# Ones and zeros in a tile of their own, and the three parts of a feature in neighbouring partitions

## The edit

ONEROW lay over the last PARTS tile; it now has memory behind all of them and holds half a row, so that each copy of ones or zeros into KSTK becomes two. ScalarE's wait for these copies ahead of its first unit is gone. The three products' rows of a feature, 16 partitions apart before, are neighbours now: product p of feature d is in partition 3d + p (plus 64 for odd heads) of both KSTK and QST.

```diff
+HALF = -(-S // 2)
...
-    ONEROW = place(parts_end - 2 * 4 * QB, "ONEROW", [64, S], f32)
+    ONEROW = place(parts_end, "ONEROW", [64, HALF], f32)
...
-                        row = ROWS_APART * odd + 16 * p
+                        row = ROWS_APART * odd
+                        rows = slice(row + p, row + NSTACK, len(PRODUCTS))
                         src = kd[l][part].rearrange("(d h two) n -> d two h n", h=H // 2, two=2)
-                        sp.dma_start(KSTK[row:row + 16, h0 // 2:h1 // 2, :].bitcast(f32),
+                        sp.dma_start(KSTK[rows, h0 // 2:h1 // 2, :].bitcast(f32),
                                      src[:, odd, h0 // 2:h1 // 2, 0:S]).then_inc(loaded, 16)
...
-                        row = ROWS_APART * odd + 16 * p
+                        row = ROWS_APART * odd
+                        rows = slice(row + p, row + NSTACK, len(PRODUCTS))
...
-                        sp.dma_start(QST[row:row + 16, bass.ds(slot * (HG // 2), HG // 2), :].bitcast(f32),
+                        sp.dma_start(QST[rows, bass.ds(slot * (HG // 2), HG // 2), :].bitcast(f32),
...
-                sp.dma_start(KSTK[row:row + NROWS - NSTACK, :, :].bitcast(f32),
-                             ONEROW[32:32 + NROWS - NSTACK, :].unsqueeze(1).to_broadcast(
-                                 [NROWS - NSTACK, H // 2, S])).then_inc(k_loaded, 16)
+                for n0, n1 in ((0, HALF), (HALF, S)):
+                    sp.dma_start(KSTK[row:row + NROWS - NSTACK, :, n0:n1].bitcast(f32),
+                                 ONEROW[32:32 + NROWS - NSTACK, 0:n1 - n0].unsqueeze(1).to_broadcast(
+                                     [NROWS - NSTACK, H // 2, n1 - n0])).then_inc(k_loaded, 16)
...
-                sp.dma_start(KSTK[row:row + 2, :, :].bitcast(f32),
-                             ONEROW[0:2, :].unsqueeze(1).to_broadcast([2, H // 2, S])).then_inc(k_loaded, 16)
+                for n0, n1 in ((0, HALF), (HALF, S)):
+                    sp.dma_start(KSTK[row:row + 2, :, n0:n1].bitcast(f32),
+                                 ONEROW[0:2, 0:n1 - n0].unsqueeze(1).to_broadcast([2, H // 2, n1 - n0])
+                                 ).then_inc(k_loaded, 16)
...
-                        pe.wait_ge(k_loaded, 64 + 96 * (l + 1))
+                        pe.wait_ge(k_loaded, 128 + 96 * (l + 1))
...
-            act.wait_ge(k_loaded, 64)
             unit_parts("k0")
```

## What the kernel has to compute

```python
q = (query @ Wq.T).reshape(B, Nq, h, dh).transpose(0, 2, 1, 3)   # layernorm(x)
k = (key @ Wk.T).reshape(B, Nk, h, dh).transpose(0, 2, 1, 3)     # context
q = _rope(q, qpos)          # layer 0 only
k = _rope(k, kpos)
scores = jnp.einsum('bhqd,bhkd->bhqk', q, k) / jnp.sqrt(jnp.float32(dh))
attn = jax.nn.softmax(scores, axis=-1)
```

## Baseline

| what | before |
|---|---|
| time, median of 3 | 2271.65 us |
| the profiled execution's own time | 2274.39 us |
| span of its profile | 2272.6 us |
| mean granted TensorE clock | 0.919 |
| busy PE / DVE / ACT / POOL | 84% / 70% / 52% / 20% |
| KSTK<-ONEROW, issues | 2 of 700.4 KB, 2 of 100.1 KB |
| KSTK<-k_parts, issues | 6 of 200.1 KB (7.0 us to landing), 6 of 600.4 KB, 6 of 800.5 KB |
| QST<-q_parts, issues | 192 of 64.0 KB |
| x_by_slot<-in_zeros, issue | 1 of 5888.0 KB, 91.4 us to landing |

### Profiler output for the unedited kernel

How to read it: one execution, slowest core, us unless ns; L and a number is a source line. 1 busy time by engine, 2 the same in 40 slices (tenths; PEclk the granted TensorE clock), 3 DMA queues, 4 the chain that set the end, 5 groups by cost and what they waited for, 6 DMA issues and landing times.

```text
span 2272.6 us, 37602 instructions
## 1 busy us (share of the span) xinstructions
PE 1909.4 (84%) x13100; PEld 1149.2 (51%) x13100; DVE 1600.2 (70%) x2300; ACT 1189.5 (52%) x2211; POOL 448.2 (20%) x399
## 2 busy tenths in 40 slices
PE   7568798989898879998889898888888699888880
PEld 3244333333333268886543333333333699788880
DVE  8477688788888055556878878888861665788882
ACT  4204577777777922222057777777777211344440
POOL 0420000000000005542200000000000204355545
PEclk9757899999999979998579999999999799999995
DMA  6695100000000080000300000000002205111113
GB/s 167 198 137 68 28 16 8 16 8 15 8 15 1 6 110 19 28 0 7 97 8 16 8 15 8 15 8 15 8 2 97 73 8 180 33 45 46 46 37 115
DMA packets 68953, 98.79 MB, mean 43 GB/s; under 512 B 10138, under 2 KB 47906, under 8 KB 68706
## 3 DMA queue, kind: packets, MB, share of 16 engines
q1 hardware_dynamic: 65762, 88.74, 16.7%
q0 software_dynamic: 3072, 8.39, 1.1%
HBM read 66.74 MB, written 33.31 MB: 44 GB/s over the span
## 4 chain that ended last, share of the span: by engine, by line
PE 55%; DVE 17%; issue 16%; POOL 6%; ACT 4%; DMA 2%; SPq 0%; DVEq 0%; POOLq 0%; ACTq 0%
PE ps L691 17%; PE ps L727 12%; PE ps L665 9%; DVE MXC L1450 8%; PE ps L827 4%; PE ps L828 4%; PE ps L829 4%; DVE VHH L1687 3%; ACT PR L1030 3%; POOL HL L1294 3%; DVE M L1489 2%; PE ps L680 2%; PE ps L656 2%; DMA KSTK<-k_parts 1%; POOL YG L1343 1%
## 5 line engine op out<-in xcount | busy, mean ns | idle before, releaser
L1030 ACT ACTIVATE PR<-ps 128x512 f32<-128x512 f32 (+1 forms) x1664 | 877.4, 614 | 302.4 <-PE ps L727 302.1
L1450 DVE TENSOR_REDUCE MXC<-ps 128x2 f32<-128x800 f32 (+1 forms) x896 | 842.9, 988 | 152.4 <-PE ps L665 149.5
L665 PE MATMUL ps<-KSTK,QST 62*128 62x400 f32 (+1 forms) x1792 | 404.2, 409 | 113.0 <-DVE MXC L1450 112.9
L727 PE MATMUL ps<-QST,KSTK 64*128 64x512 f32 (+1 forms) x1664 | 472.4, 420 | 14.3 <-issue 7.3
L691 PE MATMUL ps<-PR,VG 128*32 128x512 f32 (+1 forms) x3328 | 451.6, 615 | 15.0 <-ACT PR L1030 9.8
L665 PEld LDWEIGHTS ps<-KSTK,QST 62*128 62x128 f32 x1792 | 194.2, 187 | 402.3 <-DVE MXC L1450 354.3
L727 PEld LDWEIGHTS ps<-QST,KSTK 64*128 64x128 f32 (+1 forms) x1664 | 222.2, 184 | 197.1 <-ACT PR L1030 166.0
L1231 POOL COPY VG<-V 128x768 f32 (+1 forms) x64 | 32.0, 529 | 850.2 <-PE ps L691 850.2
L827 PE MATMUL ps<-VXH,VWH 128*128 128x256 f32 x624 | 177.7, 285 | 9.3 <-DVE VHF L1682 5.1
L828 PE MATMUL ps<-VXL,VWH 128*128 128x256 f32 x624 | 178.3, 286 | 0.0
L829 PE MATMUL ps<-VXH,VWL 128*128 128x256 f32 x624 | 177.8, 285 | 0.0
(11 more groups left out here) (188 smaller groups left out, 2603.9 us busy)
## 6 DMA issues: line engine op xcount, KB each, us to landing
QST<-q_parts SPq DMA_DIRECT2D x192, 64.0 KB
RES<-in_w SPq DMA_DIRECT2D x24, 512.0 KB, 10.1
q_parts<-PARTS SPq DMA_DIRECT2D x16, 512.0 KB, 3.6
k_parts<-PARTS SPq DMA_DIRECT2D x16, 401.0 KB, 3.4
x_by_slot<-in_zeros SPq DMA_DIRECT2D x1, 5888.0 KB, 91.4
XROWS<-x_by_slot SPq DMA_DIRECT2D x23, 256.0 KB, 2.7
y_by_slot<-YROWS SPq DMA_DIRECT2D x23, 256.0 KB, 2.1
KSTK<-k_parts SPq DMA_DIRECT2D x6, 800.5 KB
```

The costliest lines, as they stand in the source:

```text
L665: last = nc.tensor.matmul(ps[:, bank + odd_head, 0:w], QST[row:row + NROWS, kq * (HG // 2) + h, 128 * qt:128 * qt + 128], KSTK[row:row + N ...
L727: nc.tensor.matmul(ps[0:KROWS[j], score_bank(tail, c), :], KSTK[row:row + NROWS + 2, head, 128 * j:128 * j + KROWS[j]], QST[row:row + NROW ...
L1030: nc.scalar.activation(PR[p_slot(u, j, h // 2)][0:rows, h % 2, :], ps[0:rows, score_bank(tail, HG * j + h), :], ACT.Exp, scale=DH ** -0.5) ...
L1450: nc.vector.reduce_max(MXC[:, :, pair, ch], ps[:, bank:bank + 2, 0:MAXCOLS[ch][1]], AX.X).then_inc(row_taken, 1)
```

## On the chip

Change in run time: -0.51%.

The changed kernel takes 2262.27 us (median of 10 runs, 2253.53 to 2266.4) against 2273.03 us for the kernel before (10 runs beside them): the ratio is 0.9949, with a 95% interval of 0.9934 to 0.9963. The change makes the kernel faster by half a per cent, some 11 us (8 to 15 by the interval); 25 us had been forecast, and the time lies just above the range.

What follows compares the result with a forecast made beforehand. Transfers were taken to set the pace ahead of the first attention. 20 us left there, up to 3.99 at the first experts and 1 in layer 1 gave 2271.65 - 25 = 2247 us, range 2236 to 2261 (8 chances in 10).

Steps and rivals of the forecast that it cites:

- spread over 46 partitions the same keys should take about half: Ahead of the first attention: keys of 12 heads, 31.82 us into 16 neighbouring partitions, would take about half that, an estimate.
- Everything up to the fill of zeros comes 11 us earlier: Ahead of the first attention: 7 us from ScalarE's removed wait of 16.36 us, 4 from halved first keys.
- The wide pieces of group 1 lose their wait of 13.22 us as well: Group 1 of the first attention: that wait vanishes too, making 24 us earlier in all.
- Most of the excess is given back: Behind the 5.9 MB fill: it ends near 220, the stall grows to about 12 us, 20 us remain.
- What the fill costs: First attention: fill at about 70 GB/s needs some 84 us; TensorE's stall of 7.28 us grows to about 12.
- Up to 3.99 us: First experts: layer 1's keys free their weights sooner, giving up to 3.99 us.
- A last 1 us from query loads at the start of layer 1: Start of layer 1: query loads give a last 1 us.
- The other side: Key loads: rows three apart move at half the rate, 31.82 us doubles, experts delayed, near 2320 us; slower given 0.03.

## Review

### Why the prediction was right in direction and wrong in size

The main cause of the measured outcome: some 11 us come out, because each half of the change gives about 6 us and no more. With the ones and zeros alone treated anew the kernel took 2269.3 us, with the rows alone placed anew 2269.0 us, against 2275.7 us beside them. The first half takes time out of the stage ahead of the first attention: TensorE's stall there ends 4.3 us earlier, and 3.5 us are left at the first expert. The second makes the loads of keys some 1.25 times as fast (139 for 114 GB/s; with the whole change 143, and the keys of 12 heads take 26.05 us for 31.82) and not twice as fast: the stall ends 3.3 us earlier, and 4.3 us more come from the keys of layer 1, ahead of the first expert. In the whole change the trace is 8.5 us ahead when layer 1's keys are issued and 13.0 us at the first expert, where the forecast counted 20 us, 4 more at the expert and 1 behind it. A fill of 5.9 MB with zeros in the same queue, ahead of the first attention, passes on only a part of what comes earlier.

- **The failed step: "spread over 46 partitions the same keys should take about half".** That the destination throttles the load was right: the same 3.7 MB, loaded by themselves with nothing else changed, moved at 116 to 119 GB/s into neighbouring partitions, 141 into every third, and about 215 to 221 into every second, fourth or eighth. But the number of partitions that a transfer spans is not what counts, and the 31.82 us for the keys of 12 heads became 26.05 and not 16. The Trainium skill (SBUF — State Buffer, section Door 1: The DMA port swizzle) says that four neighbouring partitions and the four 32 further on share one port. By that rule rows 0, 3 and 33 of a load with step 3 meet in one port, against four rows with step 1 and two with step 2, 4 or 8. The runs agree, if a transfer goes at the pace of the port with the most rows: the rates (117, 141, 215) follow the inverse of 4, 3 and 2 within 10%. Without the partitions 32 further on, step 3 would put two rows into a four, as step 2 does, and be as fast; it was not. By the same rule steps 2 and 3 both reach 8 ports, so the number of ports reached does not explain the difference either. An estimate by the fullest port would have been at most 4/3 of 115, or 153 GB/s, instead of 230.
- **"Everything up to the fill of zeros comes 11 us earlier": it was 7.2 us.** ScalarE's removed wait for the ones and zeros was forecast at 7 us, and the first keys were issued 4.9 us earlier. The stores could not start when the first units were cut: SyncE was issuing ones and zeros until 60.3 us, as eight copies take it 21.2 us and four 10.1. The faster first keys and all else gave 2.3 us, where 4 were forecast; with the rows alone placed anew the fill was issued 1.8 us earlier.
- **"The wide pieces of group 1 lose their wait of 13.22 us as well": they still wait 8.16 us.** These are the row maxima that TensorE computes behind the keys of 12 heads. They start 12.25 us earlier, and 24 were forecast. The keys were issued at 109.3 us and those pieces start at 143.7, 34 us later; before it was 40. This is where the mis-sized load of keys costs most of the forecast.
- **"Most of the excess is given back" behind the fill: right in kind.** The stall of TensorE grew from 7.28 to 10.23 us and ended 9.15 us earlier, at 231.38, where 220 had been forecast; 8.5 us of this are left at the end of the attention, where 20 had been counted. The queue ahead of the fill was not empty at its issue, since the keys and queries were moving until about 143 us. With the fill moved behind the first layer's experts, the second group of the attention ends 13.7 us earlier in the kernel before and 16.6 us earlier in the changed one, so the fill takes back 2.9 us of the change (3.8 us by the end of the third group).
- **What the fill costs was read too low.** The prediction took it for the length of TensorE's stall. With the fill moved, the third group of the attention ends 15.3 us earlier without the change and 19.1 us with it, the first expert starts 13.3 and 17.4 us earlier, and the whole kernel takes some 20 us less in both cases, where the stalls are 7.3 and 10.2 us. In the changed kernel TensorE comes out of the stall at half the clock (0.50 granted for the next 10 us), and it does fewer matmuls ahead of it too (82 for 108 in 17 us). How the cost beyond the stall divides between these two stays open, and so does where the last few of the 20 us arise.
- **"Up to 3.99 us" from earlier weights at the first experts: right.** The lead grows from 8.5 us at the issue of layer 1's keys to 13.0 us at the first expert's first matmul, 4.5 us more. TensorE's wait of 3.99 us for the weights is gone there (1.23 us for VectorE stand in its place), and with the ones and zeros alone treated anew nothing was gained here. It is the faster load of layer 1's keys.
- **"A last 1 us from query loads at the start of layer 1": not seen.** TensorE's wait there went from 1.9 to 3.1 us. Six query loads with rows three apart take SyncE 3.9 us to issue, and 2.85 before.
- **The other side** (rows three apart move at half the rate, 2320 us) did not come: they move faster, 143 for 114 GB/s.

### What to carry to other kernels

When a load fills few partitions, ask how many of its rows fall into one group of four neighbouring partitions and the four 32 further on, not how far they spread: every second partition over 31 moved 215 GB/s and every third over 46 only 141. Before a speedup ahead of a large transfer is counted, look whether that transfer stands in the same queue and gates the next stage; here moving a fill whose zeros are first needed at 1870 us was worth nearly twice the change. Count a stall of TensorE with the slower clock behind it (here 0.50 for 10 us), and count the issuing queue's time when copies are split.

### What the runs showed of the hardware

- A DMA share of 1.0 says only that the engines are taken: it stood at 1.02 to 1.03 with 116 and with 221 GB/s of the same load.
- The copies of ones into two partitions are dear to issue: in the kernel before two of 100 KB took SyncE 8.2 us, and in the changed one four of half that size 12.25 us, 3 us each, where a 600 KB load of keys takes 0.6 to 0.8 us.
- In the changed kernel, while the fill drains, six small loads behind it take 44.5 us to issue, against 4.9 us with the fill elsewhere.
- In the changed kernel the granted clock was 0.90 in the 17 us ahead of the 10.2 us stall, 0.64 over the 11 us around it and 0.50 in the 10 us behind it, with 43 matmuls. With the fill moved it was 1.00 in all three stretches, with 64 matmuls in the last.
